# Layer-normalised x split by rows and turned by DMA in the query stage of a two-layer graph kernel

## What was changed

The normalised x is split as it lies, by rows: ScalarE makes the upper part of a whole group in one instruction, VectorE the lower part, and one transposing DMA turns both (1 MB). Its scale goes from 256 to 16, and G_M absorbs it, so that the products come out at the queries' scale. ScalarE writes the upper queries straight from PSUM, VectorE the lower ones; GpSimd's part is gone. Keys are bounded by the root of a sum of squares on ScalarE, where VectorE took the largest absolute value. Three of the four reductions of maxima across partitions go through TensorE (turn, reduce on VectorE, spread on a diagonal, multiply with ones) and no longer through GpSimd; the second and third are emitted inside the products of groups 2 and 6.

```diff
@@ SyncE @@
             def group_loads(k):
                 if k >= 2:
-                    sp.wait_ge(hT_made, GT * (k - 1))
+                    sp.wait_ge(h_lo, k - 1)
                     sp.wait_ge(r_made, k - 1)
                 if k:
                     sp.dma_start(xg[k % 2], group_rows(x, k)).then_inc(x_loaded[k % 2], 16)
+                    turn_x(k - 1)
                 if k >= 2:
                     sp.wait_ge(key_scanned, k - 1)
                 sp.dma_start(key32[:, k * GT:(k + 1) * GT, :], group_rows(key, k)).then_inc(key_loaded[k % 2], 16)
...
+            def turn_x(k):
+                sp.wait_ge(h_hi, k + 1)
+                sp.wait_ge(h_lo, k + 1)
+                if k >= 2:
+                    sp.wait_ge(q_product, DB * (k - 1))
+                sp.dma_start_transpose(hT[k % 2].rearrange("p h s a n -> p (h s a) n"),
+                                       hhl[k % 2].rearrange("p h s d -> p (h s d)")).then_inc(h_turned[k % 2], 16)
@@ GpSimd @@
-            pool.partition_all_reduce(gmx[:, 0:2], mx[:, 0:2], P, RMAX).then_inc(maxima_shared, 1)
-            def lower_queries(k):
-                for o in range(DB):
-                    pool.wait_ge(q_hi, DB * k + o + 1)
-                    pool.tensor_tensor(qst[k % 2][:, :, 1, o, :], q32[:, o % 2, :].rearrange("p (s n) -> p s n", s=GT),
-                                       qst[k % 2][:, :, 0, o, :], ALU.subtract).then_inc(q_lo, 1)
...
@@ TensorE @@
+            def turn_maxima(n, first, last):
+                pe.wait_ge(maxima_made, n)
+                pe.transpose(bank(7)[0:last - first, 0:P], mx[:, first:last], ident32[:]).then_inc(maxima_turned, 1)
+            def share_maxima(n, first, last):
+                pe.wait_ge(maxima_spread, n)
+                pe.matmul(bank(7)[:, 0:last - first], ones[0:last - first, :], md[0:last - first, 0:last - first],
+                          start=True, stop=True).then_inc(maxima_shared, 1)
...
+            SHARED_AT = {2: (2, 4, 5), NG - 2: (3, 2, 4)}
             def query_products(k):
-                pe.wait_ge(h_hi, GT * (k + 1))
-                pe.wait_ge(h_lo, GT * (k + 1))
+                pe.wait_ge(h_turned[k % 2], 16 * (k // 2) + 16)
...
+                if k in SHARED_AT:
+                    pe.wait_ge(q_lo, DB * k)
+                    turn_maxima(*SHARED_AT[k])
                 for o in range(DB):
+                    if o == DB - 2 and k in SHARED_AT:
+                        share_maxima(*SHARED_AT[k])
                     if k:
-                        pe.wait_ge(q32_made, DB * k + o - 3)
+                        pe.wait_ge(q_lo, DB * k + o - 3)
...
-            def turn_x(k):
-                for s in range(GT):
-                    for a in range(DB):
-                        last = pe.transpose(bank(s)[:, a * P:(a + 1) * P], xg[k % 2][:, s, a * P:(a + 1) * P], ident32[:])
-            for k in range(NG):
-                turn_x(k)
-                if k:
-                    query_products(k - 1)
+            for k in range(NG - 1):
+                query_products(k)
@@ ScalarE @@
+            def upper_h(k):
+                act.wait_ge(xn_made, GT * k + GT)
+                wait_from(act, h_turned[k % 2], 16 * (k // 2))
+                act.activation(hhl[k % 2][:, 0], xg[k % 2], ACT.Relu).then_inc(h_hi, 1)
+            def bound_keys(k):
+                act.wait_ge(key_loaded[k % 2], 16 * (k // 2) + 16)
+                act.activation(key_junk, key32[:, k * GT:(k + 1) * GT, :], ACT.Square, scale=SQUARES,
+                               accum_out=kmx[:, 0, k:k + 1]).then_inc(key_scanned, 1)
...
             def query(k, o):
-                act.activation(q32[:, o % 2, :], bank(4 + o), ACT.Identity, bias=cq[:, o:o + 1],
-                               scale=col(S_Q)).then_inc(q32_made, 1)
-                act.copy(qst[k % 2][:, :, 0, o, :], q32[:, o % 2, :].rearrange("p (s n) -> p s n", s=GT)).then_inc(q_hi, 1)
+                act.activation(qst[k % 2][:, :, 0, o, :], bank(4 + o).rearrange("p (s n) -> p s n", s=GT), ACT.Identity,
+                               bias=cq[:, o:o + 1], scale=1.0).then_inc(q_hi, 1)
+            act.wait_ge(weight_product, len(homes))
+            upper_h(0)
+            for k in range(1, NG + 1):
+                if k == 1:
+                    upper_h(1)
                 if 2 <= k < NG:
                     root(group(k))
                 if k >= 2:
+                    query(k - 2, 0)
                     query(k - 2, 1)
                 if 2 <= k < NG:
                     normalise(group(k))
+                    upper_h(k)
                 if k >= 2:
                     query(k - 2, 2)
                     query(k - 2, 3)
+                if k < NG:
+                    bound_values(k)
+                    bound_keys(k)
+                    bound_root(k)
@@ VectorE @@
+            def lower_queries(k, parts):
+                for o in parts:
+                    dve.wait_ge(q_hi, DB * k + o + 1)
+                    dve.scalar_tensor_tensor(qst[k % 2][:, :, 1, o, :], bank(4 + o).rearrange("p (s n) -> p s n", s=GT), cq[:, o:o + 1],
+                                             qst[k % 2][:, :, 0, o, :], ALU.add, ALU.subtract).then_inc(q_lo, 1)
             def lower_h(g):
-                for s in range(GT):
-                    dve.wait_ge(h_hi, GT * idx(g) + s + 1)
-                    dve.scalar_tensor_tensor(hT[g[1]][:, 1, :, s * P:(s + 1) * P], bank(s)..., 0.0, ...)
+                dve.wait_ge(h_hi, idx(g) + 1)
+                dve.scalar_tensor_tensor(hhl[g[1]][:, 1], xg[g[1]], 0.0, hhl[g[1]][:, 0], ALU.max, ALU.subtract).then_inc(h_lo, 1)
...
             def query_step(k):
-                row_terms(group(k - 1))
                 layernorm(group(k), BASE2)
                 if k >= 2:
-                    lower_h(group(k - 1))
+                    lower_queries(k - 2, (0,))
                 norm_scales(group(k))
-                scans(k)
+                if k >= 2:
+                    lower_queries(k - 2, (1,))
+                if k == 1:
+                    lower_h((0, 0))
+                row_terms(group(k))
+                lower_h(group(k))
+                if k >= 2:
+                    lower_queries(k - 2, (2, 3))
...
             dve.wait_ge(key_scanned, NG)
             dve.wait_ge(value_bounded, NG)
             dve.tensor_reduce(mx[:, 2:4], kmx[:], AX_X, ALU.max).then_inc(maxima_made, 1)
+            spread_maxima(2, 4, 3)
+            lower_queries(NG - 2, (0, 1))
```

More of the change, by code:

```diff
@@ L50 @@
 H_SCALE = 256.0
+X_SCALE = 16.0
 P_SHIFT = 9.0
@@ L132, in program @@
         xg = [rows32(R, 8 * n) for n in range(2)]
-        hT = [view(r, kb, 8, F16).rearrange("p (h a n) -> p h a n", h=2, a=DB) for r, kb in ((KR, 0), (R, 16))]
+        hhl = [rows16(KR, kb) for kb in (8, 16)]
+        hT = [turned16(r, kb) for r, kb in ((KR, 0), (R, 16))]
         mhl = view(R, 24, 8, F16).rearrange("p (a h d) -> p a h d", a=DB, h=2)
         qst = [view(R, kb, 8, F16).rearrange("p (s h a n) -> p s h a n", s=GT, h=2, a=DB) for kb in (64, 32)]
-        q32 = view(R, 40, 4, F32).rearrange("p (b n) -> p b n", b=2)
+        key_junk = view(R, 40, 4, BF16).rearrange("p (s d) -> p s d", s=GT)
         u_b = view(R, 44, 2, F32)
@@ L193, in program @@
         fl = sb("fl", [P, 8], F32)
+        mt, md = view(R, 75, 1, F32)[:, 0:1], view(R, 75, 1, F32)[:, 1:3]
         sc = sb("sc", [P, 16], F32)
@@ L207, in program @@
         flag = sb("flag", [P, 1], I32)
-        (G_M, G_Q, G_K, G_V, G_W2, G_W1, S_Q, S_R, G_QK, G_ALL, I_G, THR, BIG, I_O, I_S, R0) = range(16)
+        (G_M, G_Q, G_K, G_V, G_W2, G_W1, S_R, G_QK, G_ALL, I_G, THR, BIG, I_O, I_S, R0) = range(15)
         def col(n):
@@ L225, in program @@
         maxima_made, maxima_shared, dve_own, scales_made = sem("maxima_made"), sem("maxima_shared"), sem("dve_own"), sem("scales_made")
+        maxima_turned, maxima_spread, maxima_copied, w1_shared = [sem(n) for n in (
+            "maxima_turned", "maxima_spread", "maxima_copied", "w1_shared")]
         weight_hi, weight_lo, rs_made = sem("weight_hi"), sem("weight_lo"), sem("rs_made")
-        w2_scanned, w2_scaled, w1_scanned, w1_scaled, w1_hi, w1_lo, dve_weights = [sem(n) for n in (
-            "w2_scanned", "w2_scaled", "w1_scanned", "w1_scaled", "w1_hi", "w1_lo", "dve_weights")]
+        w2_scaled, w1_scanned, w1_scaled, w1_hi, w1_lo, dve_weights = [sem(n) for n in (
+            "w2_scaled", "w1_scanned", "w1_scaled", "w1_hi", "w1_lo", "dve_weights")]
         x_loaded = [sem(f"x_loaded{b}") for b in range(2)]
@@ L235, in program @@
             "var_made", "std_made", "xn_made", "h_hi", "h_lo", "r_made")]
-        hT_made, q_product, q32_made, q_hi, q_lo = [sem(n) for n in (
-            "hT_made", "q_product", "q32_made", "q_hi", "q_lo")]
+        h_relu, q_product, q_hi, q_lo = [sem(n) for n in (
+            "h_relu", "q_product", "q_hi", "q_lo")]
         q_stored = [sem(f"q_stored{b}") for b in range(2)]
```

(133 more changed lines are left out.)

8 lines of the change are left out of this document (1 added, 7 removed).

## The program it belongs to

```python
h = maximum(layernorm(x), 0)                      # x: 4096 x 512, float32
q, k, v = h @ Wq.T + bq, key @ Wk.T + bk, value @ Wv.T + bv
s = (q @ k.T) / 4096 ** 0.5 * adj                 # adj: 4096 x 4096
s = where(abs(s) < 1e-5, -1e9, s)
x = x + (softmax(s) @ v) @ Wm.T + bm
h = maximum(layernorm(x), 0)
x = x + adj @ (h @ weight) + bias
```

## Where the time went without the edit

| | |
|---|---|
| median time | 2099.15 us |
| profiled execution: its time / its span | 2101.72 us / 2099.8 us |
| TensorE matmul busy | 2058.1 us (98%) |
| VectorE busy | 1451.3 us (69%) |
| ScalarE busy | 862.4 us (41%) |
| GpSimd busy | 145.0 us (7%) |
| DMA | 325.25 MB, mean 155 GB/s |
| mean granted TensorE clock | 0.992 of full speed |

### Profiler output for the unedited kernel

One profiled execution on the slowest core, in us unless ns is written; L12 is line 12 of the kernel. 1 busy time (PEld: TensorE's weight loads), 2 busy tenths in 40 slices (PEclk: granted clock), 3 DMA queues, 4 the chain that ended last, 5 costly groups with the idle time before them and its releaser, 6 DMA issues.

```text
span 2099.8 us, 29323 instructions
## 1 busy us (share of the span) xinstructions
PE 2058.1 (98%) x11272; PEld 1121.5 (53%) x11272; DVE 1451.3 (69%) x2128; ACT 862.4 (41%) x1082; POOL 145.0 (7%) x107
## 2 busy tenths in 40 slices
PE   8897999999999999999999999999999999999999
PEld 4444444444444444444444444444444468888888
DVE  3784667887788778778877787788775764444443
ACT  3694445445545544554455445545543420000000
POOL 0231000000000000000000000000000101111110
PEclk9998999999999999999999999999999999999999
DMA  6675755755664665466546645664566545455541
GB/s 205 227 252 172 187 130 138 205 133 147 167 181 135 154 172 163 135 165 183 146 134 171 190 130 148 169 178 135 155 165 169 152 91 131 120 127 136 135 122 41
DMA packets 545330, 325.25 MB, mean 155 GB/s; under 512 B 472832, under 2 KB 472832, under 8 KB 541184
## 3 DMA queue, kind: packets, MB, share of 16 engines
q1 hardware_dynamic: 545280, 324.59, 57.0%
HBM read 139.99 MB, written 67.11 MB: 99 GB/s over the span
## 4 chain that ended last, share of the span: by engine, by line
PE 91%; ACT 3%; DMA 2%; issue 2%; DVE 1%; POOL 0%; SPq 0%; ACTq 0%; POOLq 0%
PE ps L791 32%; PE ps L802 31%; PE ps L878 19%; PE ps L855 4%; PE ps L782 3%; DMA work_region<-in_L_gnn_value_dram 1%; PE ps L668 1%; PE ps L675 1%; ACT work_region L978 1%; DMA work_region<-work_region 1%; ACT work_region L944 0%; PE ps L748 0%; ACT work_region L1017 0%; ACT work_region L983 0%; POOL work_region L615 0%
## 5 line engine op out<-in xcount | busy, mean ns | idle before, releaser
L802 PE MATMUL ps<-key_region,work_region 128*128 128x512 f16 x3072 | 671.9, 380 | 0.5 <-DMA work_region<-q_scr 0.5
L791 PE MATMUL ps<-value_region,work_region 128*128 128x512 f16 x3072 | 669.8, 380 | 2.6 <-DMA work_region<-work_region 2.6
L791 PEld LDWEIGHTS ps<-value_region,work_region 128*128 128x128 f16 x3072 | 300.7, 98 | 366.8 <-issue 5.6
L802 PEld LDWEIGHTS ps<-key_region,work_region 128*128 128x128 f16 x3072 | 301.0, 98 | 363.8 <-issue 1.9
L1393 DVE SCALAR_TENSOR_TENSOR work_region<-ps,r_s,work_region 128x512 f32<-128x512 f32 x256 | 190.7, 750 | 161.7 <-PE ps L802 149.0
L1046 ACT ACTIVATE work_region<-work_region 128x1024 f32<-128x1024 f32 x128 | 134.8, 1053 | 349.3 <-DVE work_region L1360 349.3
L1564 DVE SCALAR_TENSOR_TENSOR work_region<-ps,sc,work_region 128x256 f32<-128x256 f32 (+3 forms) x112 | 84.1, 750 | 225.8 <-PE ps L878 225.7
L1366 DVE TENSOR_TENSOR work_region<-work_region 128x1024 f16<-128x1024 f32 x128 | 156.2, 1222 | 77.0 <-ACT work_region L1064 76.9
L878 PE MATMUL ps<-key_region,work_region 128*128 128x256 f16 x1792 | 198.2, 273 | 0.0
L878 PEld LDWEIGHTS ps<-key_region,work_region 128*128 128x128 bf16 x1792 | 175.3, 98 | 20.3
L1052 ACT ACTIVATE work_region<-work_region,nbias,sc 128x1024 f32<-128x1024 f32 x128 | 158.4, 1238 | 51.0 <-DVE nbias L1386 51.0
(11 more groups left out here) (149 smaller groups left out, 1466.4 us busy)
## 6 DMA issues: line engine op xcount, KB each, us to landing
work_region<-in_adj_dram SPq DMA_DIRECT2D x32, 2048.0 KB, 8.5
adj_scr<-work_region SPq DMA_DIRECT2D x128, 256.0 KB, 2.6
work_region<-in_L_gnn_value_dram SPq DMA_DIRECT2D x12, 1024.0 KB, 8.6
work_region<-in_x_dram SPq DMA_DIRECT2D x8, 1024.0 KB, 7.7
value_region<-in_L_gnn_key_dram SPq DMA_DIRECT2D x8, 1024.0 KB, 10.2
q_scr<-work_region SPq DMA_DIRECT2D x8, 1024.0 KB, 5.3
work_region<-q_scr SPq DMA_DIRECT2D x32, 256.0 KB, 8.0
work_region<-in_x_dram SPq DMA_DIRECT2D x32, 256.0 KB, 3.9
```

Of the source, the lines that this page charges most:

```text
L791: last = pe.matmul(bank(6 + b), pT[m][:, lh * (SC // P) + k, :], VV[:, (SC // P) * m + k, rh, :], start=(m == 0 and k == 0 and i == 0), st ...
L802: last = pe.matmul(bank(n % 4), qT[s[1]][:, lh, a, :], KT[:, rh, a, n * D:(n + 1) * D], start=(i == 0), stop=(i == 3 * DB - 1))
```

## Timing with the edit

Run time went up by 1.1%.

The changed kernel took 2123.35 us (median of four runs, 2122.08 to 2125.57) against 2099.18 us before: 24.2 us slower, ratio 1.011, 95% interval 1.0097 to 1.0122. The profiled execution took 2125.57 us, with a span of 2123.7 us.

The account below looks back on a forecast made before the run. It took DMA, at 16 to 18 us a group, and the VectorE/ScalarE chain to bound the query stage: products end at 190 us against 180, one or two microseconds come back, net about +9. Predicted 2108 us, range 2094 to 2120.

Parts of the forecast that it names:

- the direction: Whole kernel: slower, chance 0.65; faster by over 0.2% had 0.22, within 0.2% 0.13.
- TensorE no longer sets the pace: Query stage: the VectorE and ScalarE chain and DMA bound it, so about 30 us taken from TensorE don't count in full.
- The 21 us of turning: Query stage: eight turnings of x at 2.7 us each, taken from TensorE.
- 16 to 18 us of DMA for a group: Query stage: four 1 MB transfers, 12.5 us at 335 GB/s, plus the turning's engine time, per group.
- 5.5 us for a turning: Turning 1 MB holds the SyncE queue 5.5 us; as much time was estimated in the DMA engines.
- 13 to 14.5 us: Query stage: serial VectorE and ScalarE chain per group, no shorter than the present period of 14 us.
- Six steps of 16 us from 57 us plus a last chain of some 14 us: Query stage: this sum has the last two groups start at about 167 us.
- the turning's issue stands in front of the next loads: SyncE queue: each turning's 5.5 us of issue precedes the next key, value and x loads.
- The wait for the maxima: Seventh group's products wait for maxima needing the last key and value group; 21 us of products can't start before it.
- The end: Stage end: 21 us of products and 2.5 of key turning end at 190 us, against 180 before.
- the forecast of +9: Whole kernel: net about 9 us slower, after one or two microseconds regained in handling the last queries.
- GpSimd's two waits: Query stage: two waits while GpSimd reduces maxima go; counted in full, they help the faster case, stage ending 7 us sooner.

## Looking back

### Why the direction was right and the size wrong

The main cause of the 24.2 us is the turning of x by DMA, with the split by rows that it needs: with the turning alone put back on TensorE the kernel took 2107.36 us against 2123.35, which is 16.0 us. The remaining 8.2 us over before belong to what came along: queries split on VectorE, key bounds on ScalarE, maxima through TensorE. Of the 16.0, most is lost at the start of the stage: against the kernel with the turning put back, the third group of x is 12.9 us late and the last 18.4 us.

**"TensorE no longer sets the pace": right.** TensorE's busy time fell by 13 us while the kernel grew by 24. The 21 us of turning that were removed were worth nothing, as the engine waits for its input in this stage.

**"16 to 18 us of DMA for a group", with 5.5 us for a turning: right as a period, and only in part as its cause.** The last five groups took 17.2 us each on average, with the DMA engines full from 75 to 175 us. By stretches of the trace that carry one kind alone, a turned MB is 3.6 to 5.1 us of full engines and a loaded one 2.6 (estimates, from 290, 207 and 402 GB/s). A plain copy in place of the turning gave 5.9 us back; a second copy took 6.8 us again, though its issue is short. So it is the engines' time and not the issue that counts there; with all x loads issued ahead of the turnings, the time moved by 0.8 us only. But with the turning on TensorE and the DMA engines 63% busy from 100 to 125 us, those five steps still took 16.1 us each: the first three are as long as with the turning by DMA (51.8 us against 50.3), and only the last two are shorter (28.7 us against 35.7).

**"13 to 14.5 us" for the chain of VectorE and ScalarE: right for the plain steps only.** With the turning on TensorE the last two steps took 14.3 us each. The three before them took 17.1, 15.5 and 19.1 us. Before the change it was 17.9, 11.4 and 20.6: those steps hold more than the chain that was added up, for instance VectorE's 4.6 us of waiting for the maxima of a weight in the third, with the turning on TensorE.

The Trainium skill, Advanced Engine Details and Errata, section X-Bar Transpose (TRN2), expects transposing DMAs at 350 to 400 GB/s and calls them as fast as regular ones. This trace differs: 207 to 218 GB/s in three stretches with a turning alone and 290 GB/s in two, against 402 GB/s for loads, all with full engines; the measurement decides.

**"Six steps of 16 us from 57 us plus a last chain of some 14 us", the term that failed.** A group's chain begins with its statistics; read so, the sum has the third group's start at 73 us, the last group's at 153 us, and the last two groups' products at 167 us. Measured are 77.8, 163.8 and 180.3 us. So the first of the six steps was 4.8 us too short in the sum, the other five 6.0 us (17.2 us each), and the last chain 2.5 us.

The first step is the one that the change made long: before, the third group's statistics began at 60.9 us, 16.9 us sooner, and that is 70% of the 24.4 us by which the last group was late. The prediction said that the turning's issue stands in front of the next loads, and gave it no time in the first round. There the third group's x was issued at 67.1 us, behind the first turning and behind key and value of the second group; before, it was issued at 54.5 us, and those two were loaded long since. Moving these loads ahead of the first turning gave 4.6 us, not 16.9, since VectorE then waited 5.5 us for the first group's queries, whose products need the turned x too. The third group's x was still issued 7.8 us after the weight products in place of 2.7, since its buffer now comes free only when the first group is split.

**The wait for the maxima: right in kind.** TensorE stood 13.6 us for them. With the reduction moved into the last group's products the kernel was 5.6 us faster. There the last group's products started 10.0 us sooner, counted from the end of the weight products, and ScalarE then waited 9.1 us for the scales made from the maxima, in place of 2.9; that this took the rest is not tested.

**The end: too small.** For products and key turning 23.5 us were forecast; from 180.3 to 206.8 us they took 26.4. The first half group took 7.60 us in place of 5.3: the granted clock was 0.50 (1.2 GHz) from 176 to 183 us, with TensorE idle until 180.2, and 0.81 from 183 to 188 us. One wait of 1 us was for the maxima. Together, 13 us of late start and 3 us of longer products, less 1 us more regained behind the stage, are the 15 us between the forecast of +9 and the measured +24.

**Taking GpSimd's two waits away gained nothing on balance.** They had cost TensorE 2.2 and 4.8 us. Even with x turned by TensorE the kernel stayed 8 us above before. There TensorE waited 5.8 and 6.9 us ahead of turning the maxima and VectorE 4.6 us for the product that shares them. That these waits are the 8 us is read from the trace and not shown: no run took them out of that kernel. One more part is seen there, the first turning at 56.3 us against 52.5 before.

### What to carry to other kernels

Before work is moved from an engine to DMA, add up the DMA time of the stage, and follow the first round apart from the steady one: what is queued behind the new transfer, what had been loaded in advance, and which buffer now comes free later. An in-order queue that begins to wait for computed data delays the loads behind it: here one left at 67.1 us in place of 54.5. Full DMA engines alone don't show that they set the pace; here three steps of five were as long with the engines 63% busy. And when an idle wait is read in a trace, ask what would bind next; here waits of 13.6 us and 12.4 us were worth 5.6 us and 4.6 us.

### What the runs showed of the hardware

- A transposing DMA of 1 MB, SBUF to SBUF in float16, kept the engines full at 207 to 218 GB/s in three stretches of the changed kernel (62 to 66, 129 to 132 and 179 to 182 us) and at 290 GB/s in two (78.4 to 80 and 148 to 149.5 us). What decides between the two rates is open. Loads ran at 402 GB/s (71 to 74 us), and the stretch with two copies a group at 365.
- Its issue held the SyncE queue for 4.7 to 5.5 us in six of eight turnings, and for 8.0 and 11.6 us in the other two (at 141.0 and 67.7 us). Plain transfers of the same size issued in 0.4 to 1.1 us there.
- Turning on TensorE in float32 took 2.7 us in most groups, against an estimate of 3.6 to 5.1 us of all DMA engines for the same x in two float16 parts.
- The granted clock from 20 to 50 us, ahead of the query stage, was 0.89 in the traces whose weight products ended at 51.8 to 53.0 us, and 0.94 in those where they ended at 49.3 to 49.9 us.
